# Two ends of a graph network kernel: the order of the first and last period, norms handed on by twos, and the last scores of one stream rectified by ScalarE

**Profile.** How to read it: one execution, slowest core, us unless ns; L and a number is a source line. 1 busy time by engine, 2 the same in 40 slices (tenths; PEclk the granted TensorE clock), 3 DMA queues, 4 the chain that set the end, 5 groups by cost and what they waited for, 6 DMA issues and landing times.

```text
span 722.3 us, 13930 instructions
## 1 busy us (share of the span) xinstructions
PE 705.0 (98%) x4674; PEld 639.7 (89%) x4674; DVE 648.3 (90%) x1908; ACT 596.6 (83%) x1345; POOL 144.3 (20%) x248
## 2 busy tenths in 40 slices
PE   6999999999999999999999999999999999999976
PEld 4888989999998999999899898999999898998965
DVE  4988888999898998989899898998989899888998
ACT  4876896997979789796988969898797978997754
POOL 2102011123140321405113141213214021121020
PEclk9999999999999999999999999999999999999999
DMA  8110104222553325614444234622256341464112
GB/s 251 53 30 1 35 24 119 60 64 56 146 147 88 79 47 151 138 59 89 116 136 78 80 63 117 176 60 71 49 147 154 81 89 33 133 145 102 60 30 59
DMA packets 88967, 65.26 MB, mean 90 GB/s; under 512 B 4800, under 2 KB 83008, under 8 KB 88896
## 3 DMA queue, kind: packets, MB, share of 16 engines
q1 hardware_dynamic: 84432, 49.20, 24.1%
q0 software_dynamic: 4032, 14.68, 11.4%
q10 hardware_dynamic: 432, 0.48, 0.3%
HBM read 41.11 MB, written 8.56 MB: 69 GB/s over the span
## 4 chain that ended last, share of the span: by engine, by line
PE 90%; DVE 6%; ACT 2%; DMA 1%; issue 1%; SPq 0%; DVEq 0%
PE ps_b L513 7%; PE ps_b L525 7%; PE ps_b L514 7%; PE ps_a L525 7%; PE ps_a L513 7%; PE ps_a L514 7%; PE ps_a L452 4%; PE ps_b L452 4%; PE ps_b L538 4%; PE ps_a L538 4%; PE ps_b L539 4%; PE ps_b L546 4%; PE ps_a L546 4%; PE ps_a L539 4%; PE ps_a L485 2%; PE ps_b L485 2%
## 5 line engine op out<-in xcount | busy, mean ns | idle before, releaser
L637 ACT ACTIVATE gates_a<-ps_a,bias 128x256 f32<-128x256 f32 (+2 forms) x312 | 157.3, 565 | 33.1 <-PE ps_a L546 24.3
L637 ACT ACTIVATE gates_b<-ps_b,bias 128x256 f32<-128x256 f32 (+2 forms) x312 | 158.8, 566 | 20.0 <-PE ps_b L546 16.7
L513 PE MATMUL ps_a<-h_hi_a,W_hi 128*128 128x256 f32 (+2 forms) x312 | 106.7, 355 | 0.0
L513 PE MATMUL ps_b<-h_hi_b,W_hi 128*128 128x256 f32 (+2 forms) x312 | 104.2, 346 | 1.1 <-DVE xo_b L862 0.5
L514 PE MATMUL ps_b<-h_hi_b,W_lo 128*128 128x256 f32 (+2 forms) x312 | 99.0, 329 | 0.0
L514 PE MATMUL ps_a<-h_hi_a,W_lo 128*128 128x256 f32 (+2 forms) x312 | 98.4, 328 | 0.0
L525 PE MATMUL ps_b<-h_lo_b,W_hi 128*128 128x256 f32 (+2 forms) x312 | 73.0, 329 | 0.0
L525 PE MATMUL ps_a<-h_lo_a,W_hi 128*128 128x256 f32 (+2 forms) x312 | 72.8, 329 | 0.0
L538 PE MATMUL ps_b<-t_hi_b,W_hi 128*128 128x256 f32 (+2 forms) x192 | 65.8, 349 | 0.0
L513 PEld LDWEIGHTS ps_a<-h_hi_a,W_hi 128*128 128x128 f32 x312 | 58.9, 189 | 7.2 <-issue 2.1
L513 PEld LDWEIGHTS ps_b<-h_hi_b,W_hi 128*128 128x128 f32 x312 | 58.9, 189 | 6.9 <-ACT gates_b L637 0.9
(11 more groups left out here) (179 smaller groups left out, 1835.5 us busy)
## 6 DMA issues: line engine op xcount, KB each, us to landing
x_res_b<-in_x SPq DMA_DIRECT2D x8, 512.0 KB, 7.4
x_res_a<-in_x SPq DMA_DIRECT2D x8, 512.0 KB, 5.6
x_norm_b<-in_x SPq DMA_DIRECT2D x7, 512.0 KB, 6.3
x_norm_a<-in_x SPq DMA_DIRECT2D x7, 512.0 KB, 4.2
hn_b<-maskT SPq DMA_DIRECT2D x7, 512.0 KB, 3.5
hT_b<-mask SPq DMA_DIRECT2D x7, 512.0 KB, 3.7
hT_b<-score_rows POOLq DMA_DIRECT2D x7, 512.0 KB, 5.3
hn_b<-score_rows POOLq DMA_DIRECT2D x7, 512.0 KB, 5.1
```

What stands on the lines that cost most here:

```text
L513: mm(ps, W_hi[:, p - 1, 0, c], x_hi, start=True, stop=False)
L637: nc.scalar.activation(S.gate[scratch(k)][:, gate, 0:w], S.ps[b.bank][:, 0:w], ACT.Tanh, bias=bias[:, c:c + 1], scale=1.0 if gate == G els ...
```

**Starting point.**

| | before |
|---|---|
| median of 3 runs | 724.38 us |
| profiled execution, its time | 724.18 us |
| profiled execution, its span | 722.3 us |
| busy: PE, VectorE (DVE), ScalarE (ACT) | 705.0, 648.3, 596.6 us |
| PE busy in 100 to 400 us | 299.93 us |
| PE busy in 0 to 10, in 10 to 20 us | 7.05, 7.36 us |
| PE busy in 700 to 710, in 710 to 723 us | 8.69, 6.52 us |
| DVE busy in 700 to 710, in 710 to 723 us | 9.76, 9.62 us |

**Computes.**

```python
# x: (128 batches, 128 rows, 128 features), adj: 128 x 128
h = relu(layernorm(x))
# L0: two graph convolutions, then an LSTM over windows of p = 1..4 rows
h = relu(adj @ (h @ Wg0 + bg0))
h = relu(adj @ (h @ Wg1 + bg1))
for p in 1, 2, 3, 4:
    last = lstm_last(Wih[p-1], Whh[p-1], bih[p-1], bhh[p-1], windows(h, p))
    h[:, p-1::p] = last            # of the whole windows
x = x + h
# L1: graph attention
h  = relu(layernorm(x))
Wh = h @ W;  s1 = Wh @ a1;  s2 = Wh @ a2
e  = leaky_relu(s1[:, :, None] + s2[:, None, :], 0.2)
e  = where(adj == 0, -inf, e)
out = x + softmax(e) @ Wh
```

**Change tried.** In START, B's statistics of the second half (`n.2 n.3 n.5 n.7`) stand ahead of `bias.0`, `bias.2` and the first product; A's and B's words at both ends have another order and another merge. In the first group the product `U` waits for two batches of the norm, and for the other two in the middle. In the last group of A, ScalarE takes both halves of the scores from PSUM, with the bias s1 and the leaky rectifier in one activation for each batch; VectorE's `add` and `leaky` do nothing there, and `top` waits for ScalarE's emptying of the bank.

```diff
+RECTIFIED = [("A", 0), ("A", 1)]
 START = {
     "B":
-        n.0 n.1 n.4 n.6 n.8 bias.0 bias.2 n.2 n.3 n.5 U.0 n.7 n.9 bias.1 bias.4 H.0 bias.3 U.1 M.0 H.1 split.1
-        split.2 R.0 r.0 M.1 split.3 load.0+1 g.0 n.0+1 R.1 o.0 i.0 n.1+1 r.1 n.2+1 t.0 n.3+1 g.1 w.0 n.4+1 h.0
+        n.0 n.1 n.4 n.6 n.8 n.2 n.3 n.5 n.7 bias.0 U.0 n.9 bias.2 bias.1 H.0 U.1 M.0 H.1 split.1 bias.3 R.0 r.0
+        M.1 split.2 load.0+1 g.0 n.0+1 R.1 i.0 t.0 r.1 o.0 n.1+1 g.1 n.4+1 n.6+1 w.0 h.0 n.8+1 i.1 t.1 l.0 o.1
...
 END = {
     "A":
-        m.0 m.1 m.4 m.2 m.6 m.3 m.5 m.7 m.8 store.0-1 m.9 V.0 V.1 W.0 W.1 W.2 S.0 add.0 S.1 add.1 leaky.0
-        leaky.1 top.0 top.1 sub.0 sub.1 exp.0 exp.1 PT.0 PT.1 out.0 out.1 out.2 store.0
+        m.0 m.1 m.2 m.4 add.0 m.3 m.5 add.1 m.6 m.7 m.8 m.9 V.0 V.1 W.0 W.1 W.2 S.0 leaky.0 S.1 leaky.1 top.0
+        sub.0 top.1 store.0-1 exp.0 sub.1 exp.1 PT.0 PT.1 out.0 out.1 out.2 store.0
     "B":
-        o.10 w.10 T.0 m.0 m.1 m.4 T.1 m.2 m.6 m.3 m.8 m.5 m.7 m.9 V.0 V.1 W.0 W.1 S.0 W.2 add.0 leaky.0 S.1
-        add.1 top.0 leaky.1 sub.0 top.1 sub.1 exp.0 PT.0 exp.1 PT.1 out.0 out.1 out.2 store.0
+        f.10 c.10 t.10 w.10 T.0 m.0 m.1 m.4 T.1 m.2 m.6 m.3 m.8 m.5 m.7 m.9 V.0 V.1 W.0 W.1 W.2 S.0 S.1 add.0
+        leaky.0 top.0 add.1 sub.0 leaky.1 exp.0 top.1 sub.1 exp.1 PT.0 PT.1 out.0 out.1 out.2 store.0
...
+def rectified(stream, half):
+    return (stream, half) in RECTIFIED
...
+            S.two_done = sem("two_done_" + c)
...
-            def by_four(b, lhs, rhs):
+            def by_four(b, lhs, rhs, middle=None):
                 take(pe, S, b)
                 for n in range(BB):
+                    if n == BB // 2 and middle:
+                        pe.wait_ge(*middle)
                     c = (k * BB + n) * P
...
+                if g == 0:
+                    pe.wait_ge(S.two_done, k + 1)
+                    by_four(block(item), S.hn, adjT_sb, (S.norm[0].done, k + 1))
+                    return
                 pe.wait_ge(S.norm[0].done, 2 * g + k + 1)
...
+                    if g == 0 and N is S.norm[0] and b == h * BB + 1:
+                        last.then_inc(S.two_done, 1)
...
+            elif kind == "leaky" and rectified("AB"[S.s], k):
+                block = S.block[f"S.{k}", k, g]
+                wait_filled(act, S, block)
+                for n in range(BB):
+                    b = k * BB + n
+                    last = nc.scalar.activation(S.prob[:, b * P:(b + 1) * P],
+                                                S.ps[block.bank][:, n * P:(n + 1) * P], ACT.Prelu,
+                                                bias=S.WhX[:, b, S1:S1 + 1], alpha=ALPHA)
+                last.then_inc(S.emptied["act"], 1)
...
-                if not spreads(g):
+                if not spreads(g) and not rectified("AB"[S.s], k):
                     b = block(f"S.{k}")
                     wait_filled(dve, S, b)
...
-                if spreads(g):
+                if spreads(g) or rectified("AB"[S.s], k):
                     return
...
-                dve.wait_ge(S.leaky_ready, g * 2 + k + 1)
+                if rectified("AB"[S.s], k):
+                    wait_emptied(dve, S, block(f"S.{k}"))
+                else:
+                    dve.wait_ge(S.leaky_ready, g * 2 + k + 1)
```

More of the change, by code:

```diff
@@ L69 @@
 START = {
[L70 to L75, removed]
@@ L76 @@
-    "B": """n.0 n.1 n.4 n.6 n.8 bias.0 bias.2 n.2 n.3 n.5 U.0 n.7 n.9 bias.1 bias.4 H.0 bias.3 U.1 M.0 H.1 split.1
-        split.2 R.0 r.0 M.1 split.3 load.0+1 g.0 n.0+1 R.1 o.0 i.0 n.1+1 r.1 n.2+1 t.0 n.3+1 g.1 w.0 n.4+1 h.0
[L78 to L85, removed]
+    "A": """n.0 n.1 n.4 n.6 n.2 n.8 n.3 n.5 U.0 n.7 n.9 H.0 U.1 M.0 H.1 R.0 M.1 r.0 R.1 load.0+1 g.0 r.1 o.0 i.0 g.1
+        i.1 n.0+1 t.0 w.0 o.1 t.1 h.0 w.1 h.1 l.0 l.1 n.1+1 n.2+1 g.2 i.2 o.2 t.2 w.2 h.2 l.2 x.3 g.3 n.4+1 q.3
+        f.3 i.3 c.3 t.3 o.3 w.3 h.3 l.3 g.4 i.4 t.4 n.6+1 n.3+1 o.4 n.5+1 w.4 n.8+1 h.4 l.4 x.5 g.5 o.5 q.5 i.5
+        f.5 c.5 t.5 w.5 h.5 x.6 l.5 n.7+1 n.9+1 g.6 q.6 f.6 o.6 i.6 c.6 t.6 w.6 h.6 l.6 g.7 i.7 o.7 t.7 w.7 h.7
+        l.7 x.8 g.8 load.0+2 o.8 q.8 f.8 x.9 i.8 c.8 t.8 w.8 h.8 l.8 g.9 f.9 q.9 i.9 c.9 o.9 t.9 w.9 h.9 x.10
+        l.9 q.10 g.10 o.10 f.10 i.10 c.10 t.10 w.10 T.0 T.1 res.0+1""".split(),
@@ new lines @@
+    "B": """n.0 n.1 n.4 n.6 n.8 n.2 n.3 n.5 n.7 bias.0 U.0 n.9 bias.2 bias.1 H.0 U.1 M.0 H.1 split.1 bias.3 R.0 r.0
+        M.1 split.2 load.0+1 g.0 n.0+1 R.1 i.0 t.0 r.1 o.0 n.1+1 g.1 n.4+1 n.6+1 w.0 h.0 n.8+1 i.1 t.1 l.0 o.1
+        n.2+1 w.1 h.1 l.1 n.3+1 n.5+1 U.0+1 split.3 g.2 i.2 o.2 n.7+1 t.2 w.2 h.2 l.2 x.3 split.4 n.9+1 g.3 q.3
+        o.3 f.3 i.3 c.3 t.3 w.3 h.3 U.1+1 l.3 g.4 i.4 o.4 t.4 H.0+1 w.4 x.5 h.4 l.4 q.5 g.5 i.5 f.5 c.5 load.0+2
+        o.5 t.5 w.5 x.6 h.5 l.5 bias.4 g.6 f.6 q.6 o.6 i.6 c.6 t.6 w.6 h.6 l.6 H.1+1 g.7 i.7 t.7 M.0+1 o.7 M.1+1
+        w.7 h.7 l.7 x.8 g.8 q.8 o.8 i.8 f.8 c.8 t.8 w.8 x.9 h.8 l.8 g.9 q.9 f.9 i.9 c.9 t.9 o.9 w.9 x.10 h.9 l.9
+        g.10 q.10 f.10 i.10 c.10 o.10 t.10 R.0+1 w.10 r.0+1 T.0 T.1 res.0+1 o.0+1 m.0 g.0+1 R.1+1 m.1 i.0+1
+        r.1+1 t.0+1 m.4 w.0+1 g.1+1 h.0+1 i.1+1 o.1+1 t.1+1 m.6 m.8 w.1+1 h.1+1 l.0+1 l.1+1 V.0 m.2 m.3 g.2+1
+        m.5 o.2+1 i.2+1 m.7 x.3+1 t.2+1 w.2+1 m.9 h.2+1 l.2+1 g.3+1 f.3+1 q.3+1 i.3+1 c.3+1 o.3+1 W.0 t.3+1
+        w.3+1 V.1 h.3+1 l.3+1 W.1 g.4+1 i.4+1 W.2 o.4+1 t.4+1 turn.0 rows.0 w.4+1 x.5+1""".split(),
@@ L106 @@
 END = {
[L107 to L113, removed]
-        m.0 m.1 m.4 m.2 m.6 m.3 m.5 m.7 m.8 store.0-1 m.9 V.0 V.1 W.0 W.1 W.2 S.0 add.0 S.1 add.1 leaky.0
-        leaky.1 top.0 top.1 sub.0 sub.1 exp.0 exp.1 PT.0 PT.1 out.0 out.1 out.2 store.0""".split(),
@@ L116 @@
[L116 to L119, removed]
-        o.10 w.10 T.0 m.0 m.1 m.4 T.1 m.2 m.6 m.3 m.8 m.5 m.7 m.9 V.0 V.1 W.0 W.1 S.0 W.2 add.0 leaky.0 S.1
-        add.1 top.0 leaky.1 sub.0 top.1 sub.1 exp.0 PT.0 exp.1 PT.1 out.0 out.1 out.2 store.0""".split(),
-}
@@ L123 @@
[L123 to L126, removed]
+    "A": """U.0 m.0-1 m.1-1 U.1 m.2-1 m.4-1 m.3-1 m.5-1 m.6-1 m.8-1 H.0 H.1 M.0 M.1 m.7-1 m.9-1 V.0-1 R.0 r.0 R.1
+        r.1 g.0 g.1 i.0 o.0 i.1 t.0 w.0 t.1 o.1 W.0-1 V.1-1 w.1 h.0 h.1 l.0 l.1 g.2 W.1-1 W.2-1 o.2 i.2 turn.0-1
+        x.3 t.2 rows.0-1 w.2 h.2 l.2 mask.0-1 g.3 q.3 f.3 o.3 i.3 c.3 add.0-1 mask.1-1 mask.2-1 mask.3-1 t.3 w.3
+        h.3 l.3 g.4 i.4 t.4 o.4 top.0-1 x.5 w.4 h.4 leaky.0-1 l.4 top.1-1 turn.1-1 g.5 q.5 f.5 o.5 add.1-1 i.5
+        leaky.1-1 c.5 t.5 w.5 x.6 tops.0-1 h.5 l.5 g.6 f.6 q.6 i.6 o.6 c.6 t.6 w.6 h.6 l.6 g.7 i.7 o.7 t.7
+        sub.0-1 w.7 x.8 h.7 l.7 g.8 sub.1-1 q.8 o.8 f.8 i.8 x.9 c.8 t.8 exp.0-1 w.8 h.8 l.8 exp.1-1 g.9 f.9 q.9
+        i.9 o.9 c.9 t.9 w.9 h.9 x.10 l.9 g.10 q.10 o.10 f.10 i.10 out.0-1 c.10 t.10 out.1-1 w.10 out.2-1 T.0 T.1
+        m.0 m.1 m.2 m.4 add.0 m.3 m.5 add.1 m.6 m.7 m.8 m.9 V.0 V.1 W.0 W.1 W.2 S.0 leaky.0 S.1 leaky.1 top.0
+        sub.0 top.1 store.0-1 exp.0 sub.1 exp.1 PT.0 PT.1 out.0 out.1 out.2 store.0""".split(),
@@ new lines @@
+    "B": """mask.0-1 h.4 l.4 add.0-1 g.5 f.5 q.5 i.5 c.5 top.0-1 t.5 o.5 add.1-1 top.1-1 mask.2-1 w.5 turn.1-1 h.5
+        tops.0-1 l.5 leaky.0-1 x.6 o.6 g.6 q.6 f.6 i.6 sub.0-1 c.6 mask.1-1 t.6 leaky.1-1 exp.0-1 w.6 h.6
+        sub.1-1 l.6 g.7 out.0-1 i.7 mask.3-1 o.7 t.7 w.7 exp.1-1 x.8 h.7 l.7 g.8 q.8 o.8 f.8 i.8 c.8 out.1-1
+        out.2-1 x.9 t.8 w.8 h.8 l.8 g.9 f.9 q.9 i.9 o.9 c.9 x.10 t.9 w.9 h.9 l.9 g.10 q.10 i.10 o.10 store.0-1
+        f.10 c.10 t.10 w.10 T.0 m.0 m.1 m.4 T.1 m.2 m.6 m.3 m.8 m.5 m.7 m.9 V.0 V.1 W.0 W.1 W.2 S.0 S.1 add.0
+        leaky.0 top.0 add.1 sub.0 leaky.1 exp.0 top.1 sub.1 exp.1 PT.0 PT.1 out.0 out.1 out.2 store.0""".split(),
+}
@@ L127 @@
+START_TURNS = ("BBBBBBBBBBABBAABBBBAAAABBABBBBABBBABBBABBBBBABBABBBBBBABBABBBBBABBABBBABBBABBBBBBBABABBBABBAABBABBAA"
+               "ABABBBBABBBABABBAAAABBBBABABBABBBABAAABBABABBBBBAAABABABBABABBBBBABABBBBABAABBBAABBABAAABBAAAAAABBAB"
+               "BBBBAABBBBBBAAAABAAABBAAABBBAABBABAAABABBAABABBABBBBBBAABBABABBBBAABAAABABBAABBBBBBBAABAAAABBBBABABA"
+               "ABAABBABAABBABBAABBAAABBAABAABABBBAABBBBBA")
 LOOP_TURNS = ("ABBABAAAAABBBABABBBABBABABBBAAAABBABBBBBBBABBAABAABBBABBBABABBABBBAAAABBBBBBAAAAAABBABABBBABBBAAAABB"
@@ L130 @@
               "BAAAAABBABABBAAABABA")
-END_TURNS = ("BAABAABAAAAABBAAAABAABABAABAABBABBBBAAAAAABBBAAAAAAAAABBBAAAAABBBBBAAAABBBBAAABBABABBBAABAAAAABBABAB"
-             "BABABBABAAAABAAAAAABAABBBAAABBABAABAAAAAABABBABAABBBABAABBAABBBAAABABBABBAAAABAAAABABAAABBAAABABABAA"
-             "AAABBAAABABAAABAAAABAAABBBBABAAAAAAAABAABBAABAABAABAAABBAABABABBBBAAABBBAAAABAABAAAABBAABBABAAAAA")
+END_TURNS = ("BABAABAAABBAAABAAABABABAAAABAAABBABBABBBAABBAAAAAAABBBAABBAAAABABAAABABAAABAABBBABBABBBAAABAAAAAABAA"
+             "ABBAABBBBBBBAAAABBABAAAABAABABABAAAAAAAABAAABAABBBBAAABABBAAABBBBABAAABBBAAABAAABAAAAABBBBAABBAAAABA"
+             "AAABBABAAAAABABAAAABBABAABABAAAAAAAABBBAABBAABAABBAAABAAAAABBBAAABBABABABBABAAABAABAAAABBABAAABAA")
 def split(item):
```

(5 more changed lines are left out.)

**Forecast.** TensorE was taken to set the time over most of the span, with gains only at the two ends: 1.9 + 0.5 + 0.2 + 1.2 = 3.8 us, from 724.4 to 720.6, less 0.2 given back: 720.8 us, range 718.0 to 723.8.

**Outcome.** The kernel needs nearly the same time, 0.39% less.

The changed kernel takes 721.34 us (median of 7 runs, 720.44 to 722.85) against 724.7 us of the kernel before (7 runs). The ratio is 0.9961, with an interval from 0.9947 to 0.9976: faster, clear of the noise but by 0.4% only, which is about 2.8 us. The forecast was 3.6 us (from 724.4 to 720.8).

What follows compares the result with a forecast made beforehand.

Steps and rivals of the forecast that it cites:

- within 0.5%: Whole kernel: the time changes by no more than 0.5% either way; chance 0.46.
- The wait for the late weights: Start: VectorE's 1.88 us idle before the second half's B statistics leaves the path, counted as 1.9 us gain.
- the way to the other side: Both ends: ScalarE's 3.3 us delay outweighs 2.40 us saved, and the first period absorbs the early start; 725.5 us.
- The clock: Start, TensorE's products after 2.20 us idle: full clock would give back 1.64 us; a third counted, 0.5 us.
- Waiting by twos: Start: U after two norms instead of four could hide half of a 1.66 us norm; 0.2 us counted.
- The end: End: A's add and leaky passes, 2.40 us, leave VectorE; half, 1.2 us, remains as gain.
- The price of ScalarE: End: ScalarE's eight activations, priced as the norm's four at 1.66 us, take 3.3 us.
- The middle: Most of the span: TensorE sets the time in the loop, which the change leaves alone.
- the split of the weights: First period: the split is pushed into it, for which 0.2 us of the gain is given back.

**Why the prediction came out in its range, and which of its steps failed.**

The main cause of the gain is the start: VectorE no longer holds B's statistics back until the late weights have landed, TensorE's gap of 2.20 us before the products of the second half closes, and its clock stays at full speed there. With the new start alone the kernel took 721.78 us (ratio 0.9963), with the whole change 721.34 us (0.9961), with the new end alone 723.78 us (0.9994, with an interval that reaches 1.0005). The forecast of 720.8 us lay 0.5 us from the measured 721.34 us, and in part by luck: the start's waits brought 0.8 to 1.0 us instead of 1.9 us and the end at most 0.4 to 0.5 us instead of 1.2 us, while the clock brought 1.43 us instead of 0.5 us. The gain of 0.4% is the case "within 0.5%", to which the forecast gave 0.46, a little less than the 0.48 for more than 0.5%.

**The wait for the late weights (1.9 us counted): right that it goes, wrong that its whole length reaches the end.** In the changed kernel the second norm began at 9.66 us instead of 11.98 us, and the first LSTM input was whole 4.61 us earlier, the gain of the clock included. Of that, 2.4 to 2.5 us reached the loop. VectorE stood in program order before the statistics of B's next group, idle for 1.91 us, for a load that lay in the queue behind two residual loads of 512 KB. With these two issued behind it, the load took 5.0 us instead of 8.8 us to land, the lead in the loop was 4.1 to 4.3 us, and the kernel took 719.85 us. So the late landing of this load took back about 1.7 us. The prediction named an early start absorbed by the first period only as the way to the other side, and no term of its sum had the load. The Trainium skill, "DMA: Bandwidth & Descriptors", section "Queues, rings and completion order", says that each DMA engine consumes the descriptors of a queue in ring order; the trace agrees, with 8.8 us to landing behind the residual loads and 5.0 us ahead of them.

**The clock (0.5 us counted): right in kind, mis-sized.** In the profile of before TensorE sat idle for 2.20 us and then ran from 14 to 18 us at granted clocks of 0.68 and 0.50; 0.50 is the 1.2 GHz level. In the changed kernel it ran at 1.00, 2.4 GHz. The two windows of before fall 1.64 us short of full clock, of which the prediction counted a third. An execution with the old start, in which the clock happened to stay at 1.00 there, had its first LSTM input 1.65 us earlier than the profiled one of before, although the products had begun only 0.22 us earlier: the clock was worth 1.43 us. So more than half of the 2.4 to 2.5 us in the loop came from the clock, and only 0.8 to 1.0 us from the waits (2.4 to 2.5 us less 1.43 us, or less the 1.6 us by which that execution led). The times point the same way: five executions of before with a mean clock of 1.000 took 722.9 us (median), 1.5 us less than ten at 0.997. The Trainium skill, "TensorE: Matmul & The Clock Gate", Part 1, says that the throttled clock is the default and that activity releases it; the trace of before agrees, with 0.50 behind its gap and 1.00 once the products had run on. That the old start alone sometimes keeps its clock also means that the gain differs from execution to execution: it is there in full only against executions of before that lose the clock.

**The order of the norms by itself.** With the statistics, and one product, put ahead of the late weights the kernel took 722.57 us (ratio 0.9981). Its second norm began only 0.62 us earlier, as VectorE then waited 1.06 us for TensorE's product with the late weights, but no window of its start was below full clock. The 0.62 us and the 1.43 us of the clock make up its lead of 2.0 to 2.1 us.

**Waiting by twos (0.2 us counted): nothing in this kernel.** With U waiting for four norms again the changed kernel took 721.35 us. U of the two halves began 0.56 and 1.23 us later, and the wait for the load shrank from 1.91 to 0.72 us: the late landing hid what the twos give. What they are worth with the load landing early was not tried.

**The end (1.2 us counted): 0.38 us at full clock, and nothing that the times show clearly.** From the last residual sum of A (T) to VectorE's last output it takes 20.72 us before and 20.36 us with the new end at full clock (20.74 us with the old end and the new start). That the two pairs of passes matter to VectorE was right: with them back on VectorE, in the new order, the stretch was 21.76 us and the kernel 723.08 us, so ScalarE's activations are worth 1.40 us there. The price of ScalarE was too high: four of its activations take 1.12 to 1.16 us, not 1.66 us. What failed was to take the rest of the order as free. With the same passes on VectorE the new order is 21.76 - 20.74 = 1.02 us longer than the old one; its chain of waits goes over passes that hang on the pass before and over GpSimd's two powers. With the activations, TensorE also waits 0.86 us for B's turned probabilities, which ScalarE empties behind A's activations; it does not wait there with the passes on VectorE.

The sum had no term for the clock at the end, and there it fell. It fell while TensorE still had products to do in three of the four profiled executions that have the activations, and in none of the four with VectorE's passes. In the changed kernel's profile it was at 0.50 behind waits of 0.84 and 0.86 us, twelve products took 2.72 us instead of 1.61 us, and the stretch was 21.52 us, longer than before the change. With the residual loads later it fell at the same place and the stretch was 21.56 us; with U waiting for four norms it fell at 697 us, well ahead of the activations (from 707 us), and the stretch was 20.62 us. So the 0.38 us hold for an execution that keeps its clock.

**The middle** was left alone, as said: the lead is 2.4 to 2.5 us at every residual sum from 86 to 631 us. The 0.2 us given back for the split of the weights was not measured by itself.

What stays open is why the gap in the start lets the clock fall in some executions and not in others; no run filled the gap without moving the work. The gap's length alone does not settle it. In the execution of before, TensorE had also been idle for 1.57 us before the product with the late weights, and in the one with the old start and full clock there for 0.26 us only; but with the norms put first it was idle for 1.74 and then 1.53 us, and the clock stayed at 1.00. What lets it fall at the end is open too.

**What to carry to other kernels.**

An early start is worth only what the next arrival lets through: look in the trace for the next load that an in-order engine meets, and issue loads in the order of their use; two loads that nothing needs before 80 us cost about 1.5 us here (721.34 against 719.85 us). A gap of TensorE is to be priced with the clock behind it, not by its length alone: here 1.43 us came on top of a gap of 2.20 us, in the executions that lost the clock. When an engine's passes are moved to another, time the new order with the passes left on the old engine; here the order alone took back 1.02 of 1.40 us.

**What the runs showed of the hardware that was not expected.**

Two kernels with the same start ran at granted clocks of 0.68 and 0.50 from 14 to 18 us in one profiled execution and at 1.00 in the other, behind gaps of TensorE of 2.20 and 1.80 us. At the end the clock fell to 0.50 behind gaps of 0.84 and 0.86 us. The times of the kernel before follow the mean granted clock of the execution: among 46 of them, the five at 1.000 took 722.9 us (median), the ten at 0.997 took 724.4 us and the five at 0.992 took 726.8 us. The ten executions with the new start and the old end all lay between 721.34 and 722.55 us, at 0.997 to 1.000.

ScalarE's rectifier with a bias column, read from PSUM, takes 1.12 to 1.16 us for four batches, where the norm's four activations with scale and bias columns from SBUF take 1.63 to 1.66 us.
